# Weight gathers issued half by half in a mixture-of-experts kernel, and one expert's W2 loaded sooner

### What is the reference?

```python
x = x + _layernorm(attention(_layernorm(x), Wq, Wk, Wv, Wo))      # 16 heads, causal, ALiBi bias
z = _layernorm(_layernorm(x)) * ln_g + ln_b                       # the FFN has a layer norm of its own
probs = softmax(z @ rW + rb)                                      # 8 experts
topv, topi = top_k(probs, 2)
w = mask / sum(mask)                                              # weights of the two chosen experts
hid = gelu(z @ W1[e] + b1[e])                                     # W1[e]: 1024 x 2048
outs = hid @ W2[e] + b2[e]                                        # W2[e]: 2048 x 1024
x = x + _layernorm(x1 + sum_e outs * w[e])                        # x1: the FFN's input
```

### What does the change do?

The two gathers of W1 and of W2 get a semaphore per half. Half q of a matrix for unit u is issued when unit u - 1 is done with that half (8 of the 16 groups for half 0), and TensorE waits for a half only where it first reads it. In GpSimd's order the scatter of unit u - 1 now stands behind both W1 gathers of unit u + 1, and the first W2 half of unit u + 1 at the end of iteration u. The load of expert 1's W2 (4 MB in four pieces), which stood between the first W1 pieces of run 1, is now issued by SyncE when the last attention matmul is done, ahead of the tail's stores.

```diff
@@ semaphores
-        s_wg = [[sem("s_wg%d_%d" % (h, q)) for q in range(2)] for h in range(2)]
+        s_wg = [[sem("s_wg%d_%d" % (h, q)) for q in range(4)] for h in range(2)]
@@ SyncE, ahead of the tail's stores
+            def w2_load(r, j):
+                e.dma_start(out=W2s[r % 2][:, j * 4096:(j + 1) * 4096],
+                            in_=rows_of(w2b, r - 1)[:, j * 4096:(j + 1) * 4096],
+                            max_dma_last_dim=2048).then_inc(s_w2l[r % 2], 16)
+
+            e.wait_ge(s_cw, 16 * 56)
+            e.wait_ge(s_pv, NST)
+            for j in range(4):
+                w2_load(1, j)
@@ SyncE, loads of the next run
-                    if k % 2:
-                        if k == 1 and r == 1:
-                            e.wait_ge(s_cw, 16 * 56)
-                        if k == 1 and r >= 2:
+                    if r >= 2 and k % 2:
+                        if k == 1:
                             e.wait_ge(s_m2, 16 * CAP * (r - 1))
-                        j = k // 2
-                        e.dma_start(out=W2s[r % 2][:, j * 4096:(j + 1) * 4096],
-                                    in_=rows_of(w2b, r - 1)[:, j * 4096:(j + 1) * 4096],
-                                    max_dma_last_dim=2048).then_inc(s_w2l[r % 2], 16)
+                        w2_load(r, k // 2)
@@ GpSimd, the gathers
-            def w1_gather(u):
-                h = u // CAP % 2
-                e.wait_ge(s_h, 16 * u)
-                for q in range(2):
-                    col = (1 + q) * NU + u
-                    e.indirect_dma_start(out=W1s[h][:, q * 8192:(q + 1) * 8192], out_offset=None, in_=w1_in,
-                                         in_offset=bass.IndirectOffsetOnAxis(idx[:, col:col + 1], 0),
-                                         bounds_check=last_w, oob_is_err=False).then_inc(s_wg[h][0], 16)
-
-            def w2_gather(u):
-                h = u // CAP % 2
-                e.wait_ge(s_m2, 16 * u)
-                for q in range(2):
-                    ...
+            def w1_gather(u, q):
+                h, col = u // CAP % 2, (1 + q) * NU + u
+                e.wait_ge(s_h, 16 * (u - 1) + 8 * (q + 1))
+                e.indirect_dma_start(out=W1s[h][:, q * 8192:(q + 1) * 8192], out_offset=None, in_=w1_in,
+                                     in_offset=bass.IndirectOffsetOnAxis(idx[:, col:col + 1], 0),
+                                     bounds_check=last_w, oob_is_err=False).then_inc(s_wg[h][q], 16)
+
+            def w2_gather(u, q):
+                h, col = u // CAP % 2, (1 + q) * NU + u
+                e.wait_ge(s_m2, 16 * (u - 1) + 8 * (q + 1))
+                ...
@@ GpSimd, the order
             for u in range(NU):
+                same = (u + 1) % CAP != 0
                 if u % CAP:
-                    w2_gather(u)
+                    w2_gather(u, 1)
                 if u + 6 < NU:
                     list_gather(u + 6)
+                if same:
+                    w1_gather(u + 1, 0)
+                if u % CAP:
+                    b2_gather(u)
+                if same:
+                    w1_gather(u + 1, 1)
                 if u == 1:
                     u_stored(e)
                 if u >= 1:
                     y_scatter(u - 1)
-                if u % CAP:
-                    b2_gather(u)
-                if (u + 1) % CAP:
-                    w1_gather(u + 1)
                 if u + 4 < NU:
                     z_gather(u + 4)
+                if same:
+                    w2_gather(u + 1, 0)
@@ TensorE, the wait for a half
-                    e.wait_ge(s_wg[r % 2][w], 32 * ((CAP - 1) * (r // 2) + i))
+                    e.wait_ge(s_wg[r % 2][2 * w + q], 16 * ((CAP - 1) * (r // 2) + i))
```

More of the change, by code:

```diff
@@ L574, in b2_gather @@
                                      bounds_check=last_b2, oob_is_err=False).then_inc(s_b2g[h], 16)
-            def w1_gather(u):
-                h = u // CAP % 2
-                e.wait_ge(s_h, 16 * u)
-                for q in range(2):
-                    col = (1 + q) * NU + u
-                    e.indirect_dma_start(out=W1s[h][:, q * 8192:(q + 1) * 8192], out_offset=None, in_=w1_in,
-                                         in_offset=bass.IndirectOffsetOnAxis(idx[:, col:col + 1], 0),
-                                         bounds_check=last_w, oob_is_err=False).then_inc(s_wg[h][0], 16)
-            def w2_gather(u):
-                h = u // CAP % 2
-                e.wait_ge(s_m2, 16 * u)
-                for q in range(2):
[L589 to L592, removed]
+            def w1_gather(u, q):
[7 more added lines that the diff above has]
+                e.wait_ge(s_m2, 16 * (u - 1) + 8 * (q + 1))
+                e.indirect_dma_start(out=W2s[h][:, q * 8192:(q + 1) * 8192], out_offset=None, in_=w2_in,
+                                     in_offset=bass.IndirectOffsetOnAxis(idx[:, col:col + 1], 0),
+                                     bounds_check=last_w, oob_is_err=False).then_inc(s_wg[h][2 + q], 16)
             def y_scatter(u):
```

### Where does the old version spend its time?

How to read it: one execution, slowest core, us unless ns; L and a number is a source line. 1 busy time by engine, 2 the same in 40 slices (tenths; PEclk the granted TensorE clock), 3 DMA queues, 4 the chain that set the end, 5 groups by cost and what they waited for, 6 DMA issues and landing times.

```text
span 1488.8 us, 31294 instructions; the slowest of 8 cores (1405.3 to 1488.8 us)
## 1 busy us (share of the span) xinstructions
PE 1199.2 (81%) x10099; PEld 665.3 (45%) x10099; DVE 674.5 (45%) x1546; ACT 613.2 (41%) x1877; POOL 398.5 (27%) x399
## 2 busy tenths in 40 slices
PE   3898999889989999617888788978889888888820
PEld 1333333222323222315666565655666566666610
DVE  4664766775535645653443333332333223322238
ACT  1345556756787787712222122212222122222237
POOL 2000001111111001044443434344433433433300
PEclk9999999999999998959998999999999989999965
DMA  9938767786699948129867567485665865828267
GB/s 202 162 47 128 142 138 142 144 141 110 116 143 146 174 91 191 67 89 274 234 157 184 152 185 200 143 227 159 184 198 126 245 171 145 239 44 263 31 178 300
DMA packets 119816, 238.62 MB, mean 160 GB/s; under 512 B 30384, under 2 KB 33840, under 8 KB 118448
## 3 DMA queue, kind: packets, MB, share of 16 engines
q0 software_dynamic: 55216, 78.29, 35.3%
q1 hardware_dynamic: 64448, 158.34, 32.4%
HBM read 785.70 MB, written 82.58 MB: 583 GB/s over the span
## 4 chain that ended last, share of the span: by engine, by line
PE 59%; DMA 17%; issue 11%; DVE 6%; DVEq 4%; ACT 2%; POOL 1%; ACTq 0%; SPq 0%; POOLq 0%
PE pb L848 22%; PE pb L656 7%; DMA W1a<-w,idx 7%; PE pb L858 6%; DMA W1b<-w,idx 6%; PE pb L712 5%; PE pb L739 5%; PE pb L665 4%; PE pb L675 3%; PE pb L744 3%; DMA WV<-wv 2%; DVEq L1014 2%; PE pb L818 1%; ACT slab L904 1%; DVEq L1233 1%
## 5 line engine op out<-in xcount | busy, mean ns | idle before, releaser
L995 ACT ACTIVATE hT<-pb,b1p 128x128 bf16<-128x128 f32 x624 | 177.7, 369 | 561.9 <-PE pb L848 503.5
L904 ACT ACTIVATE slab<-pb 128x512 bf16<-128x512 f32 (+3 forms) x896 | 316.2, 477 | 187.7 <-PE pb L712 185.4
L858 PE MATMUL pb<-W2b,hT 128*128 128x512 bf16 x640 | 141.4, 379 | 0.0
L858 PE MATMUL pb<-W2a,hT 128*128 128x512 bf16 x640 | 141.4, 379 | 0.0
L739 PE MATMUL pb<-slab,VS 128*64 128x512 bf16 (+3 forms) x640 | 125.7, 380 | 17.7 <-DVE slab L1185 15.7
L529 POOL DMA_DIRECT2D w2b<-w x56 | 31.8, 568 | 369.7 <-PE pb L712 363.8
L848 PE MATMUL pb<-zTb,W1b 128*128 128x128 bf16 x1536 | 108.4, 234 | 26.7 <-issue 17.3
L848 PE MATMUL pb<-zTa,W1a 128*128 128x128 bf16 x1536 | 102.3, 230 | 29.2 <-DMA W1a<-w,idx 19.2
L744 PE MATMUL pb<-slab,FS 128*64 128x512 bf16 (+3 forms) x640 | 118.6, 360 | 0.0
L848 PEld LDWEIGHTS pb<-zTb,W1b 128*128 128x128 bf16 x1536 | 99.5, 106 | 37.2 <-issue 35.7
L848 PEld LDWEIGHTS pb<-zTa,W1a 128*128 128x128 bf16 x1536 | 96.5, 104 | 36.3 <-issue 35.1
(11 more groups left out here) (275 smaller groups left out, 1726.8 us busy)
## 6 DMA issues: line engine op xcount, KB each, us to landing
wst<-w SPq DMA_DIRECT2D x56, 1024.0 KB
w2b<-w POOLq DMA_DIRECT2D x56, 512.0 KB
W2b<-w2b SPq DMA_DIRECT2D x16, 1024.0 KB
W2a<-w2b SPq DMA_DIRECT2D x12, 1024.0 KB
x1f<-x1d SPq DMA_DIRECT2D x4, 2048.0 KB, 27.2
accf<-accd SPq DMA_DIRECT2D x8, 1024.0 KB, 15.0
y<-accf SPq DMA_DIRECT2D x16, 512.0 KB, 4.2
xt<-x SPq DMA_DIRECT2D x15, 512.0 KB, 8.0
```

Source lines behind the costliest of these rows:

```text
L858: r = e.matmul(PB[2 * (u % 2) + hs][:, :], hT[u % 2][:, fc * 128:(fc + 1) * 128], W2s[h][:, fc * 1024 + hs * 512:fc * 1024 + hs * 512 + 51 ...
L904: r = e.activation(slab[it % 4][:, hp * 512 + a0:hp * 512 + a1], PB[2 * (it % 2) + hp][:, a0:a1], AF.Exp, bias=float(bias), scale=0.125)
L995: e.activation(hT[u % 2][:, fc * 128:(fc + 1) * 128], PB[bk][:, c0:c0 + 128], AF.Gelu, bias=b1[:, n:n + 1], scale=1.0).then_inc(s_ge, 1)
```

### How long did it take before?

| | us |
|---|---|
| median of 3 | 1483.58 |
| lowest, highest | 1481.25, 1494.88 |
| the profiled execution's own time | 1490.33 |
| its span (slowest core, 7) | 1488.8 |
| spans of cores 0 to 3 | 1438.1, 1442.6, 1417.6, 1405.3 |
| spans of cores 4 to 7 | 1460.0, 1487.5, 1462.2, 1488.8 |
| core 7: TensorE busy | 1199.2 (81%) |
| core 7: VectorE, ScalarE, GpSimd busy | 674.5, 613.2, 398.5 |

### What was predicted before the run?

The prediction took TensorE, stalled by late W1 gathers, to set the pace in the expert part. From 1484 us it took 71 of waits and 10 of slow pace, gave back 5: 1408 us, range 1378 to 1445.

### Did it help?

Run time went down by 7.9%.

The changed kernel took 0.9212 of the time of the kernel before (95% interval 0.9135 to 0.9289), about 1367 us where 1483.58 us stood. Its undisturbed runs took 1367.95 and 1370.63 us; in two others the cores of one die ran slower (1423.48 and 1448.78 us), the comparison leaves these out, and the median over all four, 1397.06 us, says little.

What follows compares the result with a forecast made beforehand.

Steps and rivals of the forecast that it cites:

- TensorE sets the pace, and the waits before W1 are real though nothing is moved: Expert part: TensorE stands still 70.9 us before W1 matmuls for gathers, about 8 us to arrive against 7 us of cover.
- All 71 us go and the W2 gathers keep their cover: Expert part: W1 halves get 11 to 12 us of cover, so nearly all 71 us go; W2 gathers keep 8 us.
- The slow pace after a stall is worth 10 us: W1 matmuls after a stall: the clock has often fallen, 3.57 us instead of 1.95 for 32; 10 us in all saved.
- The gaps without a releaser are not removed and may grow, 5 us given back: Expert part: 42.4 us of TensorE issue gaps stay and may grow with DMA work squeezed; part of 5 us given back.
- The early W2 load is worth a few us at most: First crowded expert: 4 MB taken out of a stretch where TensorE waits for other things; a few us at most.
- Casts and weight loads may become tight at 15 us per unit, part of the 5 us given back: Expert part: casts and 12 MB per expert have 15 us per unit instead of 18.5; part of 5 us given back.
- GpSimd's queue in order could cost 3 us per unit: GpSimd queue, 32 units: gathers behind waits land 3 us late each, 71 saved, 96 lost, 1509 us; chance of slower 0.03.

### Why the direction was right and the time was below the range

The main cause: the weight gathers, which mostly move nothing, made TensorE wait, and also made it pause between matmuls where the profile names no releaser (the gaps) and run at a lower granted clock; the change takes most of all three away. In the expert part of the slowest core 125.9 us went: 53 us of waits for gathers, 45 us of matmul time, 25 us of gaps. With the gathers left out the kernel took 0.9001 of the time, with the change 0.9212, so about four fifths of all that they cost is regained. The forecast saw the waits and mis-sized the other two; it had their sum at 5 us gained (10 less 5), where 70 us were.

- **TensorE sets the pace, and the waits before W1 are real though nothing is moved: right.** They fell from 70.9 to 7.8 us. In the changed kernel with the lead of the first half taken back (it waits for the end of the W1 matmuls again), and nothing else changed, they were 31 to 32 us in the mean of each die instead of 6 and 12 us. The cover was a little smaller than the 11 to 12 us forecast: in the one change of unit looked at, 9.5 us from the issue of the first half to its use.
- **All 71 us go and the W2 gathers keep their cover: over-sized.** New waits of 10.4 us came before W2 matmuls, and the net was 53 us. They come with the earlier W1 gathers and not with the W2 gathers' new places: with the W2 gathers alone half by half there were none, with the W1 gathers alone 4.3 and 10.8 us in the mean of a die, and with the first W1 half's lead taken back 1.3 and 2.2 us. A unit is shorter then, 15.8 us instead of 18.9; whether that is all of it no run shows.
- **The slow pace after a stall is worth 10 us: this is the term that failed most.** Matmul time fell by 45 us. The 10 us had no working behind them: 32 matmuls after one stall took 3.57 instead of 1.95 us, and for 26 waits that alone would be 42 us. Matmuls were busy for 643.4 us in the expert part at a mean granted clock of 0.93, and they are busy for 583 us at 1.00 with no gathers in the way. So 60 us of slow pace were there to be had, and 15 us are left. Stalls alone do part of it: on a die without gaps, waits of 82 us went with 605 us of matmul time, and with 12 us it is 586 us. The rows show the lower level itself: the granted clock was 0.52 over the slow 32 matmuls and 1.00 over the fast ones. The Trainium skill, "TensorE: Matmul & The Clock Gate", part 1, has the activity gate pass one of two levels, 1.2 or 2.4 GHz, and none between; both of these rows agree. By that rule a mean of 0.93 is an estimate of some 14% of the part at the lower level (1 - 0.5 x 0.14 = 0.93), if nothing else lowered the clock.
- **The gaps without a releaser are not removed and may grow, 5 us given back: the wrong sign.** They fell from 42.4 to 16.9 us. They come from the gathers: without these a mean of 3.3 us was left on cores 0 to 3, which had 12.7 to 37.1 us in the three other kernels profiled on that chip. And how the W2 gathers are issued matters: with the W1 gathers half by half and the two W2 gathers together at a unit's start, that die had 37.1 us of gaps; with the W2 gathers spread as well, 12.7 us, 15 us less matmul time and a part 40 us shorter. This half of the change, which the forecast took to be worth nothing, took the kernel from 0.9609 to 0.9309 of the time before. It is not enough by itself: on another chip, with the W2 gathers spread but the first W1 half not issued early, 39.3 us of gaps stayed, where the kernel before had 50.0 us. The forecast took the gaps as a cost of TensorE's own because the profile names no releaser; that they stood where GpSimd issued four or five indirect transfers in a row was visible in the timeline of the kernel before (five of them from 1093.83 to 1100.67 us, with matmuls coming by one, four and five from 1098.94 us on).
- **The early W2 load is worth a few us at most: nothing speaks against it.** With the load late again the kernel took 0.9309 (0.9209 to 0.9408) of the time before, not to be told from the 0.9212 (0.9135 to 0.9289) of the whole change; an effect of some 14 us is not shut out.
- **Casts and weight loads may become tight at 15 us per unit, part of the 5 us given back: no such cost showed.** The unit came down to 15.8 us (the forecast's own sum left 17 us). DMA moved 206 GB/s instead of 177 in the expert part of the slowest core, and no wait of TensorE for a cast or for a load of the next run's weights is among its waits.
- **GpSimd's queue in order could cost 3 us per unit: it did not happen.** At most the 10 us of W2 waits belong to it.

The sum with the measured terms, from the profiled execution of the kernel before, to which they belong: 1490.3 - 53 - 45 - 25 = 1367 us, where the profiled execution of the changed kernel took 1367.95 us. The terms are those of two different cores, each the slowest of its profile.

What stays open: by what mechanism the gathers make gaps in TensorE, and why only on one die. Both profiles of the kernel before had them, once on cores 4 to 7 (32 us in the mean) and once on cores 0 to 3 (50 us), and never over 1 us on the other die. Late instructions are one candidate. The page of the profile counts 91 packets with 1.49 MB in an instruction queue, 16 KB each. The Trainium skill, "Runtime: NRT & Kernel Launch", section "Instruction fetch mechanics", has the engine's sequencer fetch instructions in blocks of 16 KiB over a DMA queue of its own, and calls the cost mostly hidden; the size agrees, whether it was hidden here no run shows.

### What carries over to other kernels?

A transfer that moves nothing still costs its way through the queue (here about 8 us from issue to arrival); count it where an engine waits for its semaphore, and issue it when the first half of its buffer is free. Take the price of stalls from the busy time of the whole stretch and its granted clock (busy time over that of a clean stretch), not from the first instructions after a stall. Gaps without a releaser may be the work of another engine's burst of DMA issues: look at what stands beside them in the timeline before booking them as fixed, and look at all cores, since the slowest core before and after can be on different dies.

### What did the hardware show that was not expected?

- A GpSimd gather beside VectorE's cast takes up to three or four times as long to issue: 2.93 us at 1153.01, with two casts from f32 to bf16 running from 1152.71 to 1155.06, against 0.99 us in the median. In the expert part of that core, 15 of the 20 weight gathers issued beside such a cast took over 1.5 us (the longest 4.06 us), and none of the other 108 did. Issued at the half of the W1 matmuls, the gathers fall upon these casts, and GpSimd's busy time in the expert part rose from 307.84 to 348.05 us; with the lead of the first half taken back it was 299 to 306 us on all cores. The Trainium skill, "SBUF — State Buffer", section "SBUF: two separate sides", says that VectorE, in a mode that uses two ports, holds the port pair that it shares with GpSimd for a whole instruction, and that GpSimd cannot write descriptors meanwhile. The timeline fits this. That it costs part of the lead is likely; no run prices it.
- In each profile the gaps are on one die: 32 and 50 us on one half of the cores and 0.3 and 0.1 us on the other, with the same program and similar waits. In the first profile of the kernel before they were on cores 4 to 7, in the six later profiles of kernels with gathers on cores 0 to 3. Whether the chip, the execution or something else decides it, no run shows.
